# Gated cross-attention block on one core: small tensors prepared early, a batch's second half finished by ScalarE and GpSimd

## The edit

It does four things. (1) Fifteen small tensors get a place of their own for the whole kernel; the two gates are loaded by SP in the projections and their tanh is taken by ACT ahead of the last chunk; the other ten arrays are loaded by SP in slot t = 3 of the attention and prepared by POOL in slot 7. ACT and DVE no longer wait for them at the start of the attention or of the feed-forward. The gated bias is multiplied by POOL. (2) The tiles of the projections are laid out anew, and POOL waits at the start of the attention until every store of the projections has landed. (3) In batches 1 to 3 the second half of the batch before is finished by ACT (`scale_late`: five products per tile) and POOL (`late_finish`: two sums per tile); the second half's residuals wait for it tile by tile. (4) DVE takes over the two small operations at the head of `inverse_std`, and the gated columns come one projection later. The last batch's second half is still finished by DVE.

```diff
 project_phase, SP
+                sp.dma_start(small.gate_x[:], g_xattn.partition_broadcast(P)).then_inc(gate_loaded, 16)
+                sp.dma_start(small.gate_f[:], g_ffn.partition_broadcast(P)).then_inc(gate_loaded, 16)
 project_phase, ACT
             with act.Fori(1, NCH - 1) as c:
                 chunk(c, True)
+            act.wait_ge(gate_loaded, 32)
+            for gate in (small.gate_x, small.gate_f):
+                act.activation(gate[:], gate[:], ACT.Tanh)
             chunk(NCH - 1, False)
 attention_phase, SP
-            sp.dma_start(gate_x[:], g_xattn.partition_broadcast(P)).then_inc(bo_loaded, 16)
             sp.dma_start(gated_bo[:], bo.partition_broadcast(P)).then_inc(bo_loaded, 16)
+            def load_small():
+                b1, b2, b3, b4, w4, gb1, gb2, gb3, gw3, adaptive_range = small_arrays
+                with nc.allow_non_contiguous_dma(reason="a bias of one element per partition"):
+                    for tile, array in ((small.b1, b1), (small.b2, b2), (small.b3, b3), (small.gb1, gb1), (small.gb2, gb2)):
+                        sp.dma_start(tile[:], array.rearrange("(t p) -> p t", p=P)).then_inc(small_loaded, 16)
...
+                if t == 3:
+                    load_small()
 attention_phase, POOL
+                    pool.wait_ge(bo_loaded, 16)
+                    pool.tensor_tensor(gated_bo[:], gated_bo[:], small.gate_x[:].to_broadcast([P, E]), ALU.mult).then_inc(bo_ready, 1)
                     pool.wait_ge(bo_ready, 1)
...
+            def prepare_small():
+                pool.wait_ge(small_loaded, 16 * 10)
+                for tile in (small.half_b4, small.half_gb3):
+                    pool.tensor_scalar(tile[:], tile[:], 0.5, 0.0, ALU.mult, ALU.add)
...
+                pool.tensor_scalar(small.w4[:], small.w4_col[:].to_broadcast([P, P]), 1.0, 0.0, ALU.mult, ALU.add)
+                pool.tensor_scalar(small.gw3[:], small.gw3_col[:].to_broadcast([P, P]), 1.0, 0.0, ALU.mult, ALU.add)
...
+            for m in range(ET):
+                pool.wait_ge(stored[m], 64 * NCH)
+            pool.wait_ge(v_stored, 16 * NCH)
             for n in range(1, SLOTS):
...
+                if n == 7:
+                    prepare_small()
 attention_phase, ACT and DVE
-            act.wait_ge(bo_loaded, 32)
-            act.activation(gate_x[:], gate_x[:], ACT.Tanh).then_inc(gate_ready, 1)
-            dve.wait_ge(gate_ready, 1)
-            dve.tensor_scalar(gated_bo[:], gated_bo[:], gate_x[:], None, ALU.mult).then_inc(bo_ready, 1)
 ffn_phase, POOL
-                pool.dma_start(gate_x[:], g_xattn.partition_broadcast(P)).then_inc(small_loaded, 16)
...
-                pool.dma_start(gw3_col[:], gc_w3).then_inc(small_loaded, 16)
             def inverse_std(b, j):
                 k = NJ * b + j
-                pool.wait_ge(mv_ready, k + 1)
-                pool.tensor_scalar(var_eps[:], mv[:, :, 1], EPS, 1.0, ALU.add, ALU.mult).then_inc(var_ready, 1)
-                pool.tensor_scalar(neg_mean[:], mv[:, :, 0], -1.0, 0.0, ALU.mult, ALU.add).then_inc(var_ready, 1)
                 pool.wait_ge(var_ready, 2 * k + 2)
...
+            def late_finish(b, s):
+                k = TT * b + s
+                pool.wait_ge(late_scaled, k + 1)
+                pool.tensor_tensor(u[1][:, s, :], u[1][:, s, :], Bt[1][:, s, :], ALU.add).then_inc(late_base, 1)
+                pool.wait_ge(late_base, k + 1)
+                pool.tensor_tensor(u[1][:, s, :], u[1][:, s, :], x1[1][:, s, :], ALU.add).then_inc(y_ready[1], 1)
+
             def batch(b, first, more):
+                if not first:
+                    late_finish(b - 1, 0)
                 inverse_std(b, 0)
+                if not first:
+                    for s in range(1, TT):
+                        late_finish(b - 1, s)
                 split_pair(b, 0, 0)
 ffn_phase, PE batch
                 project(b, 0, 1)
+                project(b, 0, 2)
                 if not first:
                     columns(b - 1, 1)
-                project(b, 0, 2)
                 project(b, 0, 3)
 ffn_phase, ACT
-            act.wait_ge(small_loaded, 16 * 12)
-            act.activation(gate_x[:], gate_x[:], ACT.Tanh).then_inc(gate_x_ready, 1)
-            act.activation(gate_f[:], gate_f[:], ACT.Tanh).then_inc(gate_f_ready, 1)
...
+            def scale_late(b, s):
+                act.wait_ge(cols_ready, 2 * (NJ * b + 1) + 2)
+                for t in range(ET):
+                    source, sign = ((2, 1), (3, -1), (0, -1), (1, 1))[t]
+                    beta_s = cols[:, 1, 2 * s + 1:2 * s + 2] if sign > 0 else neg_cols[:, 1, s:s + 1]
+                    act.activation(u[1][:, s, t * P:(t + 1) * P], xn[1][:, s, source * P:(source + 1) * P], ACT.Copy, scale=beta_s)
+                act.activation(Bt[1][:, s, :], xn[1][:, s, :], ACT.Copy, scale=cols[:, 1, 2 * s:2 * s + 1]).then_inc(late_scaled, 1)
+
             def batch(b, first, more):
+                if not first:
+                    for s in range(TT - 1):
+                        scale_late(b - 1, s)
                 normalise(b, 0)
+                if not first:
+                    scale_late(b - 1, TT - 1)
                 split_x(b, 0, 0)
 ffn_phase, DVE
             def residual(b, j, s):
-                if k == 0:
-                    dve.wait_ge(gate_x_ready, 1)
...
+                if j == 1 and b > 0:
+                    dve.wait_ge(y_ready[1], TT * (b - 1) + s + 1)
...
             def mean_var(b, j):
...
                 last.then_inc(mv_ready, 1)
+                dve.wait_ge(mv_ready, k + 1)
+                dve.tensor_scalar(var_eps[:], mv[:, :, 1], EPS, None, ALU.add).then_inc(var_ready, 1)
+                dve.tensor_scalar(neg_mean[:], mv[:, :, 0], -1.0, None, ALU.mult).then_inc(var_ready, 1)
...
             def batch(b, first, more):
-                def finish_before(s):
-                    if not first:
-                        finish(b - 1, 1, s)
-
                 residual(b, 0, 0)
                 residual(b, 0, 1)
+                residual(b, 0, 2)
                 if not first:
                     gated_columns(b - 1, 1)
-                finish_before(0)
-                residual(b, 0, 2)
                 residual(b, 0, 3)
                 mean_var(b, 0)
-                finish_before(1)
-                finish_before(2)
                 if first:
                     prepare_weights()
                 residual(b, 1, 0)
-                finish_before(3)
                 split_x(b, 0, 0)
```

More of the change, by code:

```diff
@@ L43 @@
 SB_REST = SB_ST + 8192
+SB_SMALL = SB_END - 1536
 ds = bass.ds
@@ L90 @@
     stored: Any
+@dataclass
+class Small:
+    gate_x: Any
+    gate_f: Any
+    b1: Any
+    b2: Any
+    b3: Any
+    gb1: Any
+    gb2: Any
+    half_b4: Any
+    half_gb3: Any
+    range_3: Any
+    range_7: Any
+    w4_col: Any
+    gw3_col: Any
+    w4: Any
+    gw3: Any
 def load_weighted(sp, w, n):
@@ L577, in _ @@
             sp.sem_inc(rinv_stored, 16)
-            sp.dma_start(gate_x[:], g_xattn.partition_broadcast(P)).then_inc(bo_loaded, 16)
             sp.dma_start(gated_bo[:], bo.partition_broadcast(P)).then_inc(bo_loaded, 16)
+            def load_small():
[3 more added lines that the diff above has]
+                        sp.dma_start(tile[:], array.rearrange("(t p) -> p t", p=P)).then_inc(small_loaded, 16)
+                    for tile, array in ((small.range_3, adaptive_range), (small.half_b4, b4), (small.half_gb3, gb3)):
+                        sp.dma_start(tile[:], array.partition_broadcast(P)).then_inc(small_loaded, 16)
+                    sp.dma_start(small.w4_col[:], w4).then_inc(small_loaded, 16)
+                    sp.dma_start(small.gw3_col[:], gw3).then_inc(small_loaded, 16)
             def load_v(G):
@@ L919, in _, with ffn_phase @@
             read_rinv(NG, False)
[L930 to L931 removed]
+def ffn_phase(nc, weighted, x_bo, x_bo_stored, small, ident, wo_hi, wo_lo, w1_raw, w1_loaded, X0_hi, X0_lo, X0_loaded,
+              cn_w2, cn_w3, gc_w1, gc_w2, out):
     NJ = S // CH
@@ L1075, in ffn_phase @@
         y_base = sem("f_y_base")
-        y_ready = sem("f_y_ready")
+        y_ready = [sem(f"f_y_ready{j}") for j in range(NJ)]
+        late_scaled = sem("f_late_scaled")
+        late_base = sem("f_late_base")
         block = ctx.enter_context(nc.Block())
@@ L1150, in _ @@
             load_attention(0, 1)
-            with nc.allow_non_contiguous_dma(reason="a bias of one element per partition"):
-                pool.dma_start(gate_x[:], g_xattn.partition_broadcast(P)).then_inc(small_loaded, 16)
-                for tile, array in ((b1, cn_b1), (b2, cn_b2), (b3, cn_b3), (gb1, gc_b1), (gb2, gc_b2)):
-                    pool.dma_start(tile[:], array.rearrange("(t p) -> p t", p=P)).then_inc(small_loaded, 16)
-                for tile, array in ((gate_f, g_ffn), (range_3, adaptive_range), (half_b4, cn_b4), (half_gb3, gc_b3)):
-                    pool.dma_start(tile[:], array.partition_broadcast(P)).then_inc(small_loaded, 16)
```

(17 more changed lines are left out.)

97 lines of the change are left out of this document (34 added, 63 removed).

## The program it belongs to

```
x = x + tanh(g_xattn) * attention(layernorm(x), ctx, ctx, adj, mask)     # 16 heads, softmax over 1024 keys
x = x + tanh(g_ffn) * twist_net(layernorm(x))

twist_net(x):
    gf = sigmoid(gelu(gelu(mean_over_tokens(x) @ gc_w1 + gc_b1) @ gc_w2 + gc_b2) @ gc_w3 + gc_b3)
    out = x
    for _ in range(3):
        tf = sigmoid(gelu(gelu(gelu(out @ cn_w1 + cn_b1) @ cn_w2 + cn_b2) @ cn_w3 + cn_b3) @ cn_w4 + cn_b4)
        coupling = 0.1 + adaptive_range * (0.7 * gf + 0.3 * tf - 0.5) * 2
        out = out + coupling * twist(out)          # twist permutes the four quarters, with signs
    return out
```

## Where the time went without the edit

| | us |
|---|---|
| median of 3 runs (lowest to highest) | 1832.82 (1831.71 to 1833.32) |
| the profiled execution | 1833.06 |
| its span, first to last instruction | 1831.3 |
| PE busy / DVE busy / ACT busy / POOL busy | 1761.2 / 1455.8 / 1221.6 / 662.9 |

### Profiler output for the unedited kernel

One profiled execution on the slowest core, in us unless ns is written; L12 is line 12 of the kernel. 1 busy time (PEld: TensorE's weight loads), 2 busy tenths in 40 slices (PEclk: granted clock), 3 DMA queues, 4 the chain that ended last, 5 costly groups with the idle time before them and its releaser, 6 DMA issues. The chain is left out here.

```text
span 1831.3 us, 33695 instructions
## 1 busy us (share of the span) xinstructions
PE 1761.2 (96%) x12280; PEld 1275.1 (70%) x12280; DVE 1455.8 (79%) x2518; ACT 1221.6 (67%) x2122; POOL 662.9 (36%) x612
## 2 busy tenths in 40 slices
PE   7999997999999999999999999999799999899995
PEld 6888885777777777777777777777574764764752
DVE  6555545999999999999999999999367857848848
ACT  3222224999999999999999999999255345444542
POOL 3432422322287442586324874532333110110100
PEclk9999998999999999999999999999899999999998
DMA  7777766655467763666753767524415330330101
GB/s 264 264 256 268 258 218 173 154 150 128 131 178 180 141 136 94 179 176 133 160 117 111 216 139 151 124 67 132 139 43 176 107 92 1 107 92 0 61 1 46
DMA packets 150372, 254.60 MB, mean 139 GB/s; under 512 B 15184, under 2 KB 67664, under 8 KB 150224
## 3 DMA queue, kind: packets, MB, share of 16 engines
q1 hardware_dynamic: 99184, 157.72, 26.7%
q0 software_dynamic: 50464, 93.88, 23.2%
q10 hardware_dynamic: 576, 1.05, 0.2%
HBM read 168.44 MB, written 84.15 MB: 138 GB/s over the span
## 5 line engine op out<-in xcount | busy, mean ns | idle before, releaser
L906 DVE CUSTOM_DVE_ANT_0 a_neg<-a_sc_ps,am 128x1024 f32<-128x1024 f32 x512 | 620.9, 1213 | 1.2 <-PE a_sc_ps L755 1.2
L853 ACT ACTIVATE a_prob<-a_neg,a_row_min 128x1024 f32<-128x1024 f32 x512 | 586.5, 1145 | 6.0 <-DVE a_row_min L906 2.7
L767 PEld LDWEIGHTS a_tr_ps<-ident,a_prob 128*128 128x128 f32 x4096 | 460.4, 141 | 134.6 <-issue 100.3
L767 PE MATMUL a_tr_ps<-ident,a_prob 128*128 128x128 f32 x4096 | 546.0, 276 | 1.4 <-ACT a_probT L831 1.4
L881 DVE COPY a_probT<-a_tr_ps 128x512 f32<-128x512 f32 x512 | 353.6, 691 | 47.4 <-PE a_tr_ps L767 35.5
L831 ACT ACTIVATE a_probT<-a_tr_ps 128x512 f32<-128x512 f32 x512 | 305.6, 597 | 71.1 <-PE a_tr_ps L767 47.4
L1272 PE MATMUL f_acc<-f_u,f_w 128*128 128x512 f32 x384 | 173.2, 595 | 0.0
L673 POOL DMA_DIRECT2D a_q_st<-q_parts x144 | 79.3, 556 | 216.4 <-PE a_sc_ps L755 181.9
L788 PE MATMUL a_o_ps<-a_probT,v_first 128*32 128x256 f32 x2048 | 137.0, 385 | 0.0
L788 PE MATMUL a_o_ps<-a_probT,a_v 128*32 128x256 f32 x2048 | 136.4, 385 | 0.2 <-ACT a_probT L831 0.2
L1272 PEld LDWEIGHTS f_acc<-f_u,f_w 128*128 128x128 f32 x384 | 71.6, 190 | 92.2 <-issue 75.8
(11 more groups left out here) (232 smaller groups left out, 3018.6 us busy)
## 6 DMA issues: line engine op xcount, KB each, us to landing
a_q_st<-q_parts POOLq DMA_DIRECT2D x144, 128.0 KB, 3.0
k_first<-k_parts POOLq DMA_DIRECT2D x24, 512.0 KB, 8.4
a_k_st<-k_parts POOLq DMA_DIRECT2D x24, 512.0 KB, 7.3
a_m_raw<-mask SPq DMA_DIRECT2D x24, 512.0 KB, 5.0
a_adj_raw<-adj SPq DMA_DIRECT2D x24, 512.0 KB, 6.0
p_x_raw<-x POOLq DMA_DIRECT2D x8, 1024.0 KB, 7.2
k_parts<-p_out_hi SPq DMA_DIRECT2D x32, 256.0 KB, 3.4
k_parts<-p_out_lo SPq DMA_DIRECT2D x32, 256.0 KB, 5.8
```

The lines of the kernel that those rows point to most:

```text
L767: last = pe.transpose(tr_ps[:, half, j * P:(j + 1) * P], prob[:, r % NPROB, t * P:(t + 1) * P], ident[:])
L853: act.activation(prob[:, r % NPROB, :], neg[:, r % 2, :], ACT.Exp, scale=-1.0, bias=row_min[:, r % 2:r % 2 + 1], accum_out=row_sum[:, r // ...
L906: dve.tensor_tensor_reduce(out=neg[:, r % 2, :], in0=sc_ps[:, r % 2, :], in1=am[:, 2 * qb + qt, :], scale=-1.0, scalar=3.4e38, op0=ALU.add ...
```

## Expected

PE is busy nearly throughout, so gains come only from late starts, chiefly at the attention and feed-forward heads. -6.7 - 7.0 + 1.8 = -11.9 on 1833.06 gives 1821.2, stated as a median of 1821.0; range 1814 to 1828.

## Measured

Change in run time: -0.45%.

The changed kernel takes 1826.16 us in the median of eight runs (1823.03 to 1828.76), the kernel before 1834.78 in eight (1831.71 to 1837.55): a ratio of 0.9955, with a 95% interval of 0.9944 to 0.9966, so 8.3 us less (6.2 to 10.3). The forecast was 1821.0, in a range of 1814 to 1828; it started from 1832.82, and the 2.0 us between that and 1834.78 are no part of the change. The profiled run of after, 1823.03, is the quickest of its eight; against the profiled run of before it is 10.0 less. In what follows a stage is compared within itself, since the projections alone end up to 2.5 us apart from run to run.

A forecast was written before the change was run, and what follows sets the result against it.

The forecast's parts named there:

- Part 1: Attention head: without the wait for gate and bias row, DVE takes unit 0 at 294.2 instead of 300.9, -6.7 us.
- within 1 us: Attention head, sign to look for: the first unit starts on DVE this soon after the first scores.
- the 512 units behind it shift as a whole: Attention: the 6.7 us gained at the head carries through all the units that follow.
- the queries: Attention, unit 8: query loads delayed by POOL's wait for stores still land 3 us early; otherwise the gain could be 4.7.
- The moved pieces: Around the attention: two tanh, ten small loads on SP, gated bias and seven small operations on POOL, costed at nothing.
- Part 2: Feed-forward head: PE waits only for the second half's input at 1305.9, transposes at 1315.8 for 1322.83, -7.0 us.
- from there PE does what it did after its stand before: Feed-forward head: after the input lands, PE's 36 matmuls take 9.9 us again, first at 0.79, later ones at 0.39.
- Part 3: Heads of batches 1 to 3: normalise -0.2, split +0.8, sum +0.6 us a batch, +1.8 for three.
- the load isn't the bound: Rival, feed-forward head: PE runs through or restarts at full speed, gain -12.7, time 1815; chance 0.12.
- The loss of the attention's early start: Rival, attention: late queries at unit 8 or a fixed-time side job cancel the head's gain, time 1828; chance 0.05.
- the slower rival: Batch heads: POOL's sums stretch beside DVE; at twice their length a head loses 7.2 us, time 1841; chance 0.03.
- The finish back on DVE: Batch heads, by the skill's rule: the finish stays on DVE, part 3 is 0 and the time 1819.4.

The follow-up runs named there:

- The input first: Changed kernel, but SP waits for the second half's input to land before loading that half's rows and the weights behind them: ratio 0.9914 to the kernel before.
- POOL's sums after DVE's: Kernel loading the second half's input first, plus: power first, DVE finishes tiles 0 and 1, ACT and POOL tiles 2 and 3, POOL's sums waiting for DVE: 0.9847.
- With POOL beside DVE: The kernel in which POOL's sums wait for DVE's two tiles, without that wait, so sums and product-sums run side by side: ratio 0.9891 to the kernel before.
- the kernel with the finish back on DVE: Changed kernel with the second half's finish on DVE at its old places, variance operations back on POOL, gated columns back earlier: ratio 0.9947 to the kernel before.

## Looking back

### Why the prediction was right, and where it was off

The range and the sign hold, and the waits of parts 1 and 2 went as described. Three terms were mis-sized, and the sum, -11.9, is too good by 1.8 against the profiled run (-10.1 on the span) and by 3.6 against the medians (-8.3). On the span it is +0.4 in the projections, -4.75, -5.8, and nothing behind. That the sum is only 1.8 off is in part luck: parts 1 and 2 gave 3.2 less than forecast, and the 1.8 that part 3 was to cost did not come. Why the median gained 1.8 less than the profiled run isn't shown.

- **Part 1, -6.7.** From the first scores to unit 0 DVE now takes 1.38 for 7.5: -6.1. The forecast had 0.8, and "within 1 us" as its sign; in nine of the ten other kernels with the early gate it was 0.9, but here PE's first four matmuls met the slow clock. The step that failed is "the 512 units behind it shift as a whole": 1.5 were given back over the attention, and the stage from the first scores to the first feed-forward matmul is shorter by 4.75 (996.64 to 991.89), at the lower end of the range given, -4.7, but not for the queries, which were in time. The moved pieces cost nothing, as forecast.
- **Part 2, -7.0.** The gap of 4.93 (forecast 4.8) ends with the load. The step that failed is "from there PE does what it did after its stand before": 36 matmuls took 10.95, not 9.9, as they ran slow until about 1307, 5.3 us, where before they had for 2.9. The first feed-forward matmul to the transposes went from 32.82 to 27.05: -5.8. The same stretch is 25.9 to 27.1 in the other four kernels that load in this order. The input first takes the stand away and with it the slow clock: 19.1.
- **Part 3, +1.8.** Measured: no effect that the runs can tell. Normalise moved by -0.36 (forecast -0.2), the split by +0.4 to +0.6 (forecast +0.8), the second half by +0.1 to +0.3 (forecast +0.6). The head came out near the forecast by other rows: the products of 128x128 follow each other at 0.3 as taken, but DVE's negation was held for 1.29 by POOL's sum. The power was late anyway, behind the second sum, so this cost nothing. Residual(b, 1, 0) waited for POOL until 1436.07 and nobody waited for it, as forecast.
- **The rivals.** That the load isn't the bound fell: it was. The loss of the attention's early start came about in part, by a way not named. For the slower rival POOL's sums would have had to stretch; they stayed at 1.28. The exclusion behind it is real, but DVE is what it holds most, and the change keeps DVE's two-input work away from the sums; what they meet is one negation. With that work beside them DVE loses 4.1 us a head, of which 2.2 reach the second half's power.
- **The finish back on DVE.** By the Trainium skill's rule that elementwise work belongs on VectorE (GPSIMD Engine Reference, When to use GPSIMD) part 3 would be 0. The runs agree with that 0: finish on DVE and late finish can't be told apart. As advice it is not borne out where the two are kept apart in time: four tiles on DVE give 0.9878 (0.9858 to 0.9898), two of them on ACT and POOL after DVE 0.9847 (0.9830 to 0.9864). With POOL beside DVE, 0.9891, the times can't tell.

The best kernel of these is the one with the input first and POOL's sums after DVE's: 1808.14 us, 28 us under the kernel before and 20 under the changed one by the ratios.

### What to carry to other kernels

When a wait is taken away, ask at once what the next transfer in line shares its bandwidth with: one line that holds back rows and weights nobody wants yet brought nearly as much again (7.5 us) as the whole change (8.3). Work moved from DVE to POOL is free only where DVE has no instruction with two SBUF inputs, or a copy-like one from SBUF to SBUF, beside it; look for short DVE rows that last as long as a POOL row, and order the two engines with a wait. And a gain at the head of a long loop should be checked at its end, by comparing the same two units in both traces.

### What the hardware showed that was not expected

- A DVE instruction of 128x4 elements with a single SBUF tensor as input took 1.29 us beside a POOL sum and 0.16 without; one of 128x512 took 1.58 for 0.54. The Trainium skill, SBUF — State Buffer, section Who interferes with whom, names the 2-port modes of one-input instructions beside those with two inputs; these two rows agree with it.
- POOL is held too, but less: its power of 128x4 took 1.46 beside DVE's product-sums and 1.03 alone, its first sum 1.78 for 1.28.
- Score matmuls took 416 ns or 414 with the small tiles of the attention 32 bytes apart: 1.5 us in 890, and each of the fourteen traces (ten with 416, four with 414) is on the side of its layout.
- After a stand of nearly the same length PE's matmuls ran at the slow clock for 5.3 us in the changed kernel, and in the kernel with the finish back on DVE the 36 matmuls behind a stand of 4.87 were through in 9.9; a stand's price is no constant.
- PE's clock also fell where PE hardly stood. In five of the seven kernels with the input first it was granted at 0.50 once in the middle of batch 0 (1338 to 1340 with the sums after DVE), though the longest stand ahead of it is the same in all seven, 0.67 to 0.71 us. Four of the five took 129.1 us for that batch, the two without the fall 127.9; what decides it stays open.
